# One vision block on one core: the scale floor as a column of the maxima, gate maxima in halves, all silu products on VectorE

**Profile.** One profiled execution on the slowest core, in us unless ns is written; L12 is line 12 of the kernel. 1 busy time (PEld: TensorE's weight loads), 2 busy tenths in 40 slices (PEclk: granted clock), 3 DMA queues, 4 the chain that ended last, 5 costly groups with the idle time before them and its releaser, 6 DMA issues.

```text
span 149.7 us, 1981 instructions
## 1 busy us (share of the span) xinstructions
PE 129.1 (86%) x691; PEld 102.1 (68%) x691; DVE 120.7 (81%) x228; ACT 83.7 (56%) x160; POOL 22.9 (15%) x36
## 2 busy tenths in 40 slices
PE   6999989997698999999999988799999045696992
PEld 6867767994477777777777766568776035594771
DVE  0042698999999999689999489995489968999983
ACT  0312714975248769750775149646679597944400
POOL 3000000000000000000000000000059979760000
PEclk9999999999999999999999999999999955559999
DMA  4999992000000000000000000000000000000004
GB/s 147 329 391 415 425 414 111 0 0 0 0 2 0 7 0 0 0 0 0 0 4 0 0 0 0 0 4 2 0 0 0 0 0 4 0 0 0 0 0 158
DMA packets 4040, 9.03 MB, mean 60 GB/s; under 512 B 576, under 2 KB 2624, under 8 KB 3776
## 3 DMA queue, kind: packets, MB, share of 16 engines
q1 hardware_dynamic: 3024, 8.13, 14.2%
q10 hardware_dynamic: 1008, 0.80, 1.6%
HBM read 8.34 MB, written 0.59 MB: 60 GB/s over the span
## 4 chain that ended last, share of the span: by engine, by line
PE 52%; DVE 29%; POOL 7%; ACT 6%; issue 5%; DVEq 0%; POOLq 0%; ACTq 0%
PE ps L1074 16%; PE ps L1254 10%; PE ps L1336 4%; PE ps L1331 4%; PE ps L1332 4%; PE ps L1092 4%; PE ps L1083 4%; POOL arena L317 3%; DVE mx L1016 3%; PE ps L1165 3%; POOL arena L325 2%; DVE ffn_lo L656 2%; DVE arena L1020 2%; POOL arena L330 2%; PE ps L1179 2%
## 5 line engine op out<-in xcount | busy, mean ns | idle before, releaser
L1165 PE MATMUL ps<-mean_w 128*128 128x128 f32 x136 | 21.2, 323 | 3.9 <-POOL arena L341 1.4
L1165 PEld LDWEIGHTS ps<-mean_w 128*128 128x128 f32 x136 | 20.4, 235 | 5.0 <-POOL arena L341 1.8
L317 POOL TENSOR_SCALAR arena<-arena,fac 128x576 int16<-128x576 f32 x5 | 5.9, 1179 | 71.0 <-DVE fac L939 71.0
L1074 PE MATMUL ps<-xk,wkey 128*128 128x288 f32 x64 | 16.1, 407 | 0.0
L1254 PE MATMUL ps<-front,wval 128*128 128x288 f32 x64 | 16.0, 406 | 0.0
L561 ACT ACTIVATE arena<-ps,wrow 128x288 f32<-128x288 f32 x24 | 11.5, 497 | 5.8 <-PE ps L1336 5.8
L1074 PEld LDWEIGHTS ps<-xk,wkey 128*128 128x128 f32 x64 | 12.1, 190 | 3.6 <-issue 0.4
L1254 PEld LDWEIGHTS ps<-front,wval 128*128 128x128 f32 x64 | 12.2, 190 | 3.4
L1331 PE MATMUL ps<-x_hi,ffn_hi 128*128 128x288 f16 x48 | 12.7, 286 | 0.6 <-DVE x_hi L957 0.6
L1332 PE MATMUL ps<-x_hi,ffn_lo 128*128 128x288 f16 x48 | 12.7, 286 | 0.0
L462 ACT ACTIVATE front<-ps 128x288 f32<-128x288 f32 x16 | 6.6, 410 | 8.8 <-PE ps L1074 8.6
(11 more groups left out here) (163 smaller groups left out, 309.6 us busy)
## 6 DMA issues: line engine op xcount, KB each, us to landing
wkey<-wkey_dram SPq DMA_DIRECT2D x1, 1024.0 KB, 10.7
wval<-wval_dram SPq DMA_DIRECT2D x1, 1024.0 KB, 12.5
front<-patches_dram SPq DMA_DIRECT2D x6, 144.0 KB, 4.4
front<-patches_dram SPq DMA_DIRECT2D x1, 864.0 KB, 6.6
front<-wtok_dram ACTq DMA_DIRECT2D x6, 128.0 KB, 4.6
ffn_raw<-wgate_dram SPq DMA_DIRECT2D x1, 768.0 KB, 8.6
ffn_raw<-wup_dram SPq DMA_DIRECT2D x1, 768.0 KB, 14.0
ffn_raw<-wdown_dram SPq DMA_DIRECT2D x1, 768.0 KB, 15.4
```

What stands on the lines that cost most here:

```text
L317: pool.tensor_scalar(dst[:, m, :], src[:, m, :], fac[:, i:i + 1], 0.0, ALU.mult, ALU.add)\
L1074: last = pe.matmul(dst, w[:, k, m * P:(m + 1) * P], src[:, c, k, :], start=(k == 0), stop=(k == blocks - 1))
L1165: pe.matmul(ps[:, b, 0:P], mean_w[:, :], mean_w[:, :], start=True, stop=True)
```

**Starting point.**

| | us |
|---|---|
| runs shown | 154.19, 151.56, 152.87; median 152.87 |
| the profiled execution, own time | 151.53 |
| its span, first to last instruction | 149.7 |
| busy in the span: TensorE / VectorE / ScalarE / GpSimd | 129.1 / 120.7 / 83.7 / 22.9 |
| mean granted TensorE clock | 0.954 of full |

**Computes.**

```python
def act_qdq(x):
    qmax = 2.0 ** (ACT_BITS - 1) - 1.0
    scale = jnp.maximum(jnp.max(jnp.abs(x)) / qmax, 1e-12)
    return jnp.clip(jnp.round(x / scale), -qmax - 1.0, qmax) * scale
x = act_qdq(x)
up = act_qdq(x @ lpbq_dequant(w_up).T)
gate = act_qdq(x @ lpbq_dequant(w_gate).T)
sig = fixed_qdq_u16(jax.nn.sigmoid(gate))
gate = act_qdq(gate * sig)
o = act_qdq(gate * up)
return o @ lpbq_dequant(w_down).T
```

**Modification.** Each mx row gets a further column that holds the floor of the maximum (TINY x QMAX in the units of that scale), written once by GpSimd for scale 0 and by worth() for the others; so top is never below the floor, isc goes, fac is 1/top, and the multiplication by QMAX moves into the conversions: a second operation in those of VectorE, in place of adding 0.0 in those of GpSimd. ScalarE's conversions take a new column facq = fac x QMAX, made by VectorE for scales 2, 3 and 4 (scale_act). Gate's maxima are taken for each half tile, twelve instead of six. up_max(0) moves behind the conversion of gate row 0. The silu products of rows 4 and 5 move to VectorE, and ScalarE's four copies for them go. The float copy of up row 5 moves from VectorE to ScalarE. TensorE's queue is not touched.

```diff
-POOLED = (4, 5)
...
+            pool.memset(mx[:, 0, CH:CH + 1], TINY * QMAX).then_inc(const_ready, 1)
...
-                pool.tensor_scalar(dst[:, m, :], src[:, m, :], fac[:, i:i + 1], 0.0, ALU.mult, ALU.add)\
+                pool.tensor_scalar(dst[:, m, :], src[:, m, :], fac[:, i:i + 1], QMAX, ALU.mult, ALU.mult)\
...
-            for j, m in enumerate(POOLED):
-                pool.wait_ge(gate_f_ready, j + 1)
-                pool.wait_ge(sig_f_ready, j + 1)
-                pool.tensor_tensor(sig[:, m, :], sig_f[:, j, :], gate_f[:, j, :], ALU.mult)\
-                    .then_inc(silu_pool_ready, 1)
...
-                act.activation(dst[:, m, :], src[:, m, :], ACT.Copy, scale=fac[:, i:i + 1]).then_inc(ready, 1)
+                act.activation(dst[:, m, :], src[:, m, :], ACT.Copy, scale=facq[:, i:i + 1]).then_inc(ready, 1)
...
-            for j, m in enumerate(POOLED):
-                act.wait_ge(gq_ready, m)
-                act.activation(gate_f[:, j, :], gate_q[:, m, :], ACT.Copy).then_inc(gate_f_ready, 1)
-                act.wait_ge(sigq_ready, m + 1)
-                act.activation(sig_f[:, j, :], sig_q[:, m, :], ACT.Copy).then_inc(sig_f_ready, 1)
-            act.wait_ge(fac_ready, 3)
+            act.wait_ge(facq_ready, 1)
...
             to_int(up_q, up, 2, 0, uq_ready)
-            act.wait_ge(fac_ready, 4)
+            act.wait_ge(uq_pool_ready, 1)
+            act.activation(up_f[2], up_q[:, 5, :], ACT.Copy).then_inc(up_f5_ready, 1)
+            act.wait_ge(facq_ready, 2)
...
-                small(dve.tensor_scalar(isc[:, i:i + 1], top[:, i:i + 1], 1.0 / QMAX, TINY if one is None else one[1],
-                                        ALU.mult, ALU.max))
-                dve.reciprocal(fac[:, i:i + 1], isc[:, i:i + 1]).then_inc(fac_ready, 1)
-                dve.tensor_scalar(sc[:, i:i + 1], isc[:, i:i + 1], 1.0 if one is None else one[0], None, ALU.mult)\
-                    .then_inc(scale_ready, 1)
-
-            def worth(i, a, b):
+                dve.reciprocal(fac[:, i:i + 1], top[:, i:i + 1]).then_inc(fac_ready, 1)
+                dve.tensor_scalar(sc[:, i:i + 1], top[:, i:i + 1], 1.0 if one is None else one, 1.0 / QMAX, ALU.mult,
+                                  ALU.mult).then_inc(scale_ready, 1)
+
+            def scale_act(i):
+                dve.wait_ge(fac_ready, i + 1)
+                dve.tensor_scalar(facq[:, i:i + 1], fac[:, i:i + 1], QMAX, None, ALU.mult).then_inc(facq_ready, 1)
+
+            def worth(i, a, b, guards):
                 small(dve.tensor_scalar(raw[:, i:i + 1], a, b, None, ALU.mult))
                 small(dve.reciprocal(unit[:, i:i + 1], raw[:, i:i + 1]))
-                small(dve.tensor_scalar(unit[:, i:i + 1], unit[:, i:i + 1], TINY, None, ALU.mult))
-                return raw[:, i:i + 1], unit[:, i:i + 1]
+                for j, n in guards:
+                    last = dve.tensor_scalar(mx[:, j, n:n + 1], unit[:, i:i + 1], TINY * QMAX, None, ALU.mult)
+                small(last)
+                return raw[:, i:i + 1]
...
-                dve.tensor_scalar(cols(x_q, c), cols(dev, c), fac[:, 0:1], None, ALU.mult).then_inc(xq_ready, 1)
+                dve.tensor_scalar(cols(x_q, c), cols(dev, c), fac[:, 0:1], QMAX, ALU.mult, ALU.mult).then_inc(xq_ready, 1)
...
             for m in range(FK):
-                dve.wait_ge(gate_ready, CH * (m + 1))
-                dve.tensor_reduce(mx[:, 1, m:m + 1], gate[:, m, :], AX.X, ALU.max, apply_absolute_value=True)\
-                    .then_inc(mx_ready, 1)
+                for c in range(CH):
+                    n = CH * m + c
+                    dve.wait_ge(gate_ready, n + 1)
+                    dve.tensor_reduce(mx[:, 1, n:n + 1], gate[:, m, c * CT:(c + 1) * CT], AX.X, ALU.max,
+                                      apply_absolute_value=True).then_inc(mx_ready, 1)
...
             core_max(1)
-            up_max(0)
             scale(1, by_x)
             dve.wait_ge(fac_ready, 2)
-            dve.tensor_scalar(gate_q[:, 0, :], gate[:, 0, :], fac[:, 1:2], None, ALU.mult).then_inc(gq0_ready, 1)
+            dve.tensor_scalar(gate_q[:, 0, :], gate[:, 0, :], fac[:, 1:2], QMAX, ALU.mult, ALU.mult).then_inc(gq0_ready, 1)
+            up_max(0)
...
-                if m < POOLED[0]:
+                if m < FK:
...
                 if m == 4:
                     scale(2, by_x)
+                    scale_act(2)
             reduce_max(3, FK, mxsilu_ready, FK)
-            dve.wait_ge(uq_pool_ready, 1)
-            dve.tensor_copy(up_f[2], up_q[:, 5, :]).then_inc(up_f5_ready, 1)
             core_max(3)
             scale(3, by_silu)
+            scale_act(3)
```

More of the change, by code:

```diff
@@ L152, in rows @@
             return t[:, :, :, :].rearrange("p c b t -> p c (b t)")
-        gate_f, sig_f = rows(xk), rows(xv)
         up_f, silu_f = ((rows(tmp)[:, 0, :], rows(tmp)[:, 1, :], rows(dm)[:, 0, :]),
@@ L159, in build @@
         x_lo = sb("x_lo", P, CH, FB, CT, dtype=fp16)
-        mx = sb("mx", P, 5, FK)
+        mx = sb("mx", P, 5, CH * FK + 1)
         mx1 = sb("mx1", P, 5)
@@ L163, in build @@
         sc = sb("sc", P, 5)
-        isc = sb("isc", P, 5)
+        facq = sb("facq", P, 5)
         fac = sb("fac", P, 5)
@@ L215, in build @@
                              "fac_ready", "scale_ready"))
-        gate_f_ready, sig_f_ready, up_f_ready, silu_f_ready, silu_pool_ready, prod_pool_ready = (
-            sem(n) for n in ("gate_f_ready", "sig_f_ready", "up_f_ready", "silu_f_ready", "silu_pool_ready",
-                             "prod_pool_ready"))
+        up_f_ready, silu_f_ready, prod_pool_ready = (
+            sem(n) for n in ("up_f_ready", "silu_f_ready", "prod_pool_ready"))
         mxup_ready, mxsilu_ready = sem("mxup_ready"), sem("mxsilu_ready")
+        facq_ready = sem("facq_ready")
         xq_ready, xhi_ready, xlo_ready = sem("xq_ready"), sem("xhi_ready"), sem("xlo_ready")
@@ L599, in _ @@
             weights_out(6, 9)
-            act.wait_ge(fac_ready, 5)
+            act.wait_ge(facq_ready, 3)
             for m in range(1, FK):
@@ L822, in channel_out @@
                     dve.tensor_tensor(h[:, c, b, :], h[:, c, b, :], xv[:, c, b, :], ALU.add).then_inc(h2_ready, 1)
-            dve.wait_ge(const_ready, 8)
+            dve.wait_ge(const_ready, 9)
             dve.wait_ge(dma["in_vecs"], 16)
@@ L919, in reduce_max @@
                 dve.wait_ge(ready, seen)
-                dve.tensor_reduce(mx1[:, i:i + 1], mx[:, i, 0:count], AX.X, ALU.max).then_inc(mx1_ready, 1)
+                dve.tensor_reduce(mx1[:, i:i + 1], mx[:, i, 0:count + 1], AX.X, ALU.max).then_inc(mx1_ready, 1)
             def core_max(i):
@@ L961, in _ @@
             dve.wait_ge(scale_ready, 1)
-            by_x = worth(1, sc[:, 0:1], 1.0)
+            by_x = worth(1, sc[:, 0:1], 1.0, ((1, CH * FK), (2, FK)))
             for m in range(FK):
-                dve.wait_ge(gate_ready, CH * (m + 1))
-                dve.tensor_reduce(mx[:, 1, m:m + 1], gate[:, m, :], AX.X, ALU.max, apply_absolute_value=True)\
-                    .then_inc(mx_ready, 1)
+                for c in range(CH):
[3 more added lines that the diff above has]
+                                      apply_absolute_value=True).then_inc(mx_ready, 1)
             def up_max(m):
@@ L970, in up_max @@
                     .then_inc(mxup_ready, 1)
-            reduce_max(1, FK, mx_ready, CH + FK)
+            reduce_max(1, CH * FK, mx_ready, CH + CH * FK)
             core_max(1)
-            up_max(0)
             scale(1, by_x)
             dve.wait_ge(fac_ready, 2)
-            dve.tensor_scalar(gate_q[:, 0, :], gate[:, 0, :], fac[:, 1:2], None, ALU.mult).then_inc(gq0_ready, 1)
+            dve.tensor_scalar(gate_q[:, 0, :], gate[:, 0, :], fac[:, 1:2], QMAX, ALU.mult, ALU.mult).then_inc(gq0_ready, 1)
+            up_max(0)
             up_max(1)
             dve.wait_ge(scale_ready, 2)
-            by_silu = worth(3, sc[:, 1:2], 1.0 / 65536.0)
+            by_silu = worth(3, sc[:, 1:2], 1.0 / 65536.0, ((3, FK),))
             for m in range(FK + 1):
-                if m < POOLED[0]:
+                if m < FK:
                     dve.wait_ge(sigq_ready, m + 1)
@@ L994, in _ @@
                 if m:
[L995 to L998, removed]
+                    dve.wait_ge(silu_ready, m)
                     dve.tensor_reduce(mx[:, 3, m - 1:m], sig[:, m - 1, :], AX.X, ALU.max,
@@ L1022, in _ @@
             dve.wait_ge(fac_ready, 4)
-            dve.tensor_scalar(silu_q[:, 0, :], sig[:, 0, :], fac[:, 3:4], None, ALU.mult).then_inc(tq0_ready, 1)
+            dve.tensor_scalar(silu_q[:, 0, :], sig[:, 0, :], fac[:, 3:4], QMAX, ALU.mult, ALU.mult).then_inc(tq0_ready, 1)
             dve.wait_ge(uq_ready, 3)
@@ L1027, in _ @@
             dve.wait_ge(scale_ready, 4)
-            by_prod = worth(4, sc[:, 2:3], sc[:, 3:4])
+            by_prod = worth(4, sc[:, 2:3], sc[:, 3:4], ((4, FK),))
             dve.wait_ge(uq_pool_ready, 2)
@@ L1037, in _ @@
                 product_max(m)
```

(5 more changed lines are left out.)

**Forecast.** No engine alone binds from 110 us; stages follow one another, scales passing through VectorE. 0.96 at the transposition, 0.10 for core_max and 0.25 - 0.11 for isc against facq give 1.20: 151.53 - 1.20 = 150.3 us, range 149.1 to 152.4.

**Effect.** New time over old: 0.9897, so faster.

Median of 15 runs 151.05 us (150.3 to 152.82) against 153.15 (151.56 to 154.19) for the kernel before; the ratio is 0.9897, with a 95% interval of 0.986 to 0.9934. The ratio leaves disturbed executions of both kernels out. The profiled execution took 150.40 with a span of 148.6, so 1.13 less than the one before; forecast were 1.20 and 150.3.

What follows compares the result with a forecast made beforehand.

Steps and rivals of the forecast that it cites:

- First scale and halves: Up to the first sigmoid: dropping isc gains 0.19 us, half-tile gate maxima 0.27, so GpSimd's first sig_q comes 0.46 earlier.
- not collected: Gate factor comes 1.05 us earlier, but the first sigmoid gains only 0.27, held by ScalarE's fourth evacuation of up.
- Silu stage: Silu loop to fac of scale 3: loop moves by 0.46 us, reciprocal at 124.91 where isc stood at 126.00, 1.09 earlier.
- the port at the fifth one: VectorE's new fifth silu product comes 0.21 us behind GpSimd's last sig_q and ends 0.61 after it.
- ScalarE late, the race: Product stage: silu_q 3 only about 0.6 us earlier; VectorE's second product (127.50) beats GpSimd's first (127.44) to the port.
- the rule: Shared port of VectorE and GpSimd: VectorE wins unless GpSimd is ahead by more than about 0.11 us.
- the first rival: GpSimd wins the port at 127.44; the gain is only 0.64 us, time 150.9; chance 0.30.
- TensorE: Fifth transposition waits behind 12 warm products taking 5.10 us, starts at 134.67 instead of 135.63; 0.96 remains.
- the term of 0.10 for core_max: Ahead of the down projection: 0.10 us gained since core_max no longer queues behind the weights' subtraction.
- The slow form of two operations: Rival: VectorE's wide two-operation multiplications by fac take 0.75 us, not 0.52; +0.3, time 151.8; chance 0.08.
- The clock: Rival: TensorE's clock stays at half through the warm products; down projection 1.6 us later, time 153.1; chance 0.06.

Runs made afterwards that it cites:

- the run with facq: Changed kernel with GpSimd's conversions multiplying by facq (made for scale 1 too) and adding 0.0, instead of fac and QMAX; ratio to the kernel before 0.9953.
- the control: The changed kernel measured once more, nothing altered; ratio to the kernel before 0.992.
- the run with 32768 and the moved worth(): Changed kernel with GpSimd's sigmoid conversion as 32768 times 2.0 and the last worth() behind VectorE's first product maximum; ratio to the kernel before 0.9829.

**Why the prediction was right.**

**First scale and halves.** Right: 0.46 forecast, 0.53 measured at the first sigmoid. The transposition of scale 1 came at 13.01 behind the first reduction, against 13.47 (108.17 less 94.70): 0.46. The step called most of the 1.05 at fac "not collected"; in the run with the halves alone the conversion of gate row 0 came too late, and only 0.09 of the 0.27 arrived.

**Silu stage.** Wrong by 0.67, and here one step failed: "the loop is unchanged to its fourth product and moves by 0.46 as a whole". It turned from a loop bound by VectorE (1.98 a row) into one bound by GpSimd (2.16). Without the gaps the same working gives 13.88 and the run 13.81. The six products themselves, the port at the fifth one (1.15 long), facq, and the way to the fac of scale 3 (1.05 from the reduction, forecast 1.04) came as written.

**ScalarE late, the race.** The outcome was right, the rule was not. ScalarE was late as forecast (its silu_q 3 0.94 behind fac 3, forecast 0.96), and VectorE's second product stood 2.46 behind fac 3 instead of 2.59, which made it first by 0.04 rather than second by 0.06. Had it been second by 0.06, the first rival would have been likely: in the run with facq 0.02 to 0.03 was enough for GpSimd. So the step chose the right winner by a threshold that does not hold here, and that is luck.

**TensorE.** Wrong in its size: 1.96 forecast from the reduction to the conversion, 1.30 measured. The warm products were taken with the 5.10 of one profile. They took 4.57 in the next, 2.94 in the control, and there the fifth transposition was not behind them at all:

```profile
131.25 2.94 PE L1160 MATMUL ps<-mean_w 128*128 128x128 f32 x24 [2.34 <-POOL arena L335]
135.49 0.32 PE L1312 MATMUL ps<-ident,mx 128*128 128x128 f32 x1 [1.30 <-DVE mx L911]
```

At 5.49 the wait does come, with 2.14 in that stretch (the run with 32768 and the moved worth()):

```profile
130.95 5.49 PE L1160 MATMUL ps<-mean_w 128*128 128x128 f32 x24 [1.76 <-POOL arena L335]
136.23 0.42 PE L1312 MATMUL ps<-ident,mx 128*128 128x128 f32 x1
```

So the mechanism is there, and the price of the 24 passes is that of the clock. The granted clock was 1.00, 2.4 GHz, through the 2.94, and 0.50, 1.2 GHz, through the 5.49. Over the 5.10 of the profile before it was 0.55 and over the 4.57 of the one after 0.63, since it changed while they ran. The forecast took such a mixture for a price. Where the transposition is not late, the weights' subtraction on VectorE covers it, in the profile after too (134.51 to 135.19, core_max at 135.13), so the term of 0.10 for core_max did not come.

The two errors, +0.67 and -0.66, cancel. What is left is 0.23 at the products (8.55 instead of 8.78) and 0.07 at the first sigmoid; 1.20 against 1.13 (1.49 less the 0.36 of scatter ahead of it) is partly luck.

**Rivals.** The slow form of two operations did not come: 0.51 to 0.52 at each of VectorE's wide conversions, the end of the bounds that I chose. The clock did not cost the changed kernel anything in its profile: the down projection ran at 2.4 GHz and kept its 10.71. The prices of that rival were too high: at 1.2 GHz the 12 warm products took 5.49, not 6.3, and the six behind them take 2.77 (last section), not 3.2.

**What to carry to other kernels.**

When two engines share a port, a few hundredths at one start can be worth a whole instruction: look for such a pair in the chain, and move the smaller work out from in front of the engine that should win. Undo one part at a time before saying which part of a change pays: here the halves alone could not be told from nothing, and the move of two products paid mostly two steps later. A span taken from one profile for work that depends on the clock is not a price; take it at a known granted clock.

**What was not expected of the hardware.**

GpSimd's instructions follow each other with 0.02 of overlap in one kernel and 0.09 of gap in another, with the same waits; over the loop that is 0.74. The gap goes with the change to and from the conversion by fac and QMAX; what makes it is open.

The 24 passes took 2.94 in eight profiles and 4.57 to 5.49 in six. One kernel, the changed one, had 4.57 in the profile after and 2.94 in the control, so this is no effect of an edit; what decides it was not found. Where they were short and the product maxima long, TensorE then sat idle for 3.2, and the clock was low at the transposition. The kernel before with multiply by 1.0:

```profile
130.58 2.94 PE L1165 MATMUL ps<-mean_w 128*128 128x128 f32 x24 [1.42 <-POOL arena L341]
136.71 0.48 PE L1317 MATMUL ps<-ident,mx 128*128 128x128 f32 x1 [3.19 <-DVE mx L920]
136.98 2.77 PE L1165 MATMUL ps<-mean_w 128*128 128x128 f32 x12
```

After 3.19 of idling the transposition takes 0.48 and the six warm products 2.77, against 0.32 and 1.50 where the clock is 2.4 GHz, and the stretch to the last output is 11.15 instead of 10.72. The granted clock of its 40 slices falls to 5, returns to 8 and 9 and falls to 5 again before it is up for the rest:

```profile
PEclk9999999999999999999999999999999755895999
```

With the changed kernel's shorter tail the idle time there is 1.3 (control) and the clock stays up, so a part of the two medians' distance, 2.1, may lie here; that was not separated.
